# Gate attention's tiles 4 to 7 and the product Wo A in the tail of the first cross attention, and two projection banks in grouped attention

**Profile.** How to read it: one execution, slowest core, us unless ns; L and a number is a source line. 1 busy time by engine, 2 the same in 40 slices (tenths; PEclk the granted TensorE clock), 3 DMA queues, 4 the chain that set the end, 5 groups by cost and what they waited for, 6 DMA issues and landing times. The chain is left out here.

```text
span 3313.6 us, 57589 instructions
## 1 busy us (share of the span) xinstructions
PE 2990.0 (90%) x21843; PEld 1749.3 (53%) x21844; DVE 2117.8 (64%) x2708; ACT 1517.2 (46%) x2623; POOL 928.4 (28%) x1390
## 2 busy tenths in 40 slices
PE   7999979999899869999995999799999997979997
PEld 4444323333566548888884776222222225767775
DVE  4666679998455543544534445999999992651167
ACT  3232328777432233333332332399999985321132
POOL 3454432333200001112110355323333331001154
PEclk9999969999899989999997999799999997989999
DMA  3222535555300044545433123423333333349976
GB/s 121 76 84 87 148 89 142 159 160 157 117 31 12 3 143 121 157 123 165 133 119 114 46 83 90 117 88 97 92 97 101 95 102 99 107 144 374 388 238 175
DMA packets 371013, 413.55 MB, mean 125 GB/s; under 512 B 62561, under 2 KB 247393, under 8 KB 369506
## 3 DMA queue, kind: packets, MB, share of 16 engines
q1 hardware_dynamic: 214672, 253.56, 24.6%
q10 hardware_dynamic: 133538, 99.12, 9.7%
q0 software_dynamic: 22528, 57.19, 5.6%
HBM read 299.82 MB, written 108.92 MB: 123 GB/s over the span
## 5 line engine op out<-in xcount | busy, mean ns | idle before, releaser
L238 DVE TENSOR_REDUCE c_maxes<-c_s 128x2 f32<-128x1024 f32 x768 | 899.6, 1211 | 28.0 <-PE c_s L228 26.5
L523 ACT ACTIVATE c_probs<-c_st 128x512 f32<-128x512 f32 x1536 | 834.4, 597 | 161.2 <-PE c_st L445 149.0
L462 PE MATMUL c_o<-c_probs,c_v_aug 128*32 128x256 f32 x6144 | 496.1, 395 | 46.3 <-ACT c_o_raw L533 28.6
L228 PE MATMUL c_s<-c_k_st,c_q_st 48*128 48x512 bf16 (+1 forms) x1536 | 341.1, 441 | 39.5 <-DVE c_maxes L238 32.9
L445 PE MATMUL c_st<-c_q_st,c_k_st 51*128 51x512 bf16 (+1 forms) x1536 | 320.3, 393 | 7.0 <-DVE c_y L566 5.1
L228 PEld LDWEIGHTS c_s<-c_k_st,c_q_st 48*128 48x128 bf16 (+1 forms) x1536 | 99.8, 127 | 368.8 <-issue 243.0
L462 PEld LDWEIGHTS c_o<-c_probs,c_v_aug 128*32 128x32 f32 x6144 | 124.3, 108 | 317.0 <-issue 213.0
L3145 DVE TENSOR_TENSOR f_w_lo<-f_w_raw,f_w_hi 128x1536 fp32r<-128x1536 f32 x64 | 117.2, 1831 | 105.9 <-ACT f_w_hi L3066 105.9
L445 PEld LDWEIGHTS c_st<-c_q_st,c_k_st 51*128 51x128 bf16 (+1 forms) x1536 | 143.2, 126 | 56.8 <-issue 23.1
L3066 ACT ACTIVATE f_w_hi<-f_w_raw 128x1536 fp32r<-128x1536 f32 x64 | 95.2, 1488 | 90.9 <-PE f_out_ps L3016 61.8
L3212 POOL CAST f_parts<-f_ctx 128x512 bf16<-128x512 f32 x16 | 12.7, 796 | 440.2 <-DMA f_ctx<-in_ctx 440.2
(11 more groups left out here) (424 smaller groups left out, 5958.4 us busy)
## 6 DMA issues: line engine op xcount, KB each, us to landing
f_w_raw<-in_f_win ACTq DMA_DIRECT2D x94, 256.0 KB, 3.1
f_w_raw<-in_f_wup ACTq DMA_DIRECT2D x94, 256.0 KB, 3.4
f_w_raw<-in_f_wdown ACTq DMA_DIRECT2D x94, 256.0 KB, 3.6
c_o_dram<-c_o_raw SPq DMA_DIRECT2D x64, 256.0 KB, 2.6
f_x<-x_dram SPq DMA_DIRECT2D x48, 256.0 KB, 3.6
c_k_dram<-f_parts ACTq DMA_DIRECT2D x96, 128.0 KB, 2.6
c_q_dram<-a_parts SPq DMA_DIRECT2D x96, 128.0 KB, 2.5
c_q_st<-c_q_dram SPq DMA_DIRECT2D x128, 96.0 KB, 2.2
```

Of the source, the lines that this page charges most:

```text
L228: mm = nc.tensor.matmul(s1_ps[:, i, half, :], q_st[r:r + ROWS, s, i, tt * P:(tt + 1) * P], k_st[r:r + ROWS, s, i, :], start=True, stop=True)
L238: nc.vector.tensor_reduce(maxes[:, j % 2, :].rearrange("p (h r) -> p h r", h=2)[:, :, i * KT + tt], s1_ps[:, i, :, :], AX.X, ALU.max).then ...
L462: mm = nc.tensor.matmul(o_ps[32 * h:32 * h + 32, queries], v_aug[:, (j // NG) % NBS, st, head_of(j, h), :], probs[:, (st * 4 + i * 2 + hal ...
L523: nc.scalar.activation(probs[:, e % 8, :], st_ps[:, st_bank(j, e), :], ACT.Exp).then_inc(exp_done, 1)
```

**Starting point.**

| | us |
|---|---|
| median of 3 runs | 3331.52 (3330.3 to 3332.4) |
| the profiled execution | 3315.34 |
| its span, from the first instruction to the last | 3313.6 |
| PE busy in it | 2990.0 (90%) |
| DVE busy | 2117.8 (64%) |
| ACT busy | 1517.2 (46%) |
| POOL busy | 928.4 (28%) |

**Task.**

```python
x = _layernorm(x + _L0_attn_ref(x, Wq, Wk, Wv, Wo, b_out))        # causal, 32 query heads, 8 key/value heads
x = _layernorm(x + _L0_xattn_ref(x, ctx_2048, Wq, bq, ...))       # 8 heads over channels, keys and values from ctx
x = _layernorm(x + _L0_ffn_ref(x, ln1_w, ln2_w, Wq, Wk, Wv, Wo, A, B, W_in_base, W_up_base, W_down))

# inside _L0_ffn_ref
attn = _attention(_rmsnorm(hidden_states, ln1_w), Wq, Wk, Wv, Wo)  # causal, 16 heads of 32
mod = MOD_SCALE * jnp.tanh(attn @ A)                               # A: 512 x 16
h = _rmsnorm(residual, ln2_w)
gate_pre = h @ W_in_base.T + mod * (h @ A) @ B
```

**Change tried.** Two parts. First, the guest work grows: tiles 4 to 7 are loaded, scaled, transposed and split inside the cross attention's tail, and the product Wo A is made there as well. The statistics are taken for four tiles at once (`statistics(dve, 1)`, `more_power`, `scale`), the transposes go into banks of `sc_ps` and `o_ps` (`second_bank`), and DVE alone splits the tiles (`first_tile`). Loads move earlier in SP's list, and the gate attention's head loses all of this on PE, DVE, ACT, POOL and SP. Second, `proj_ps` of grouped attention gets a second bank; projections alternate between the two in their order on PE (`filled`, `turn_of`), and each waits only for the projection two before it.

```diff
+                    if lead:
+                        lead.more_power(pool)
                     normalize(B - 1, B - 1, B // 2 - 1)
...
             def sync_unit(self, sp, j):
                 if j == 7:
+                    for n in range(4, 8):
+                        load(sp, n)
                     store_h(sp, 0)
...
             def load_more(self, sp):
                 store_h(sp, 2)
                 store_h(sp, 3)
+                sp.dma_start(a_w[:, :, :], a_d).then_inc(w_ld[3], 16)
+                load_weights(sp, 3, wo_d)
                 for n in range(4, 8):
-                    load(sp, n)
+                    store_h(sp, n)
...
             def more_products(self, pe):
+                for n in range(4, 8):
+                    pe.wait_ge(rms_done, n + 1)
+                    for dk in range(DK):
+                        mm = nc.tensor.transpose(second_bank(n)[:, dk * P:(dk + 1) * P], x[:, n % 4, dk * P:(dk + 1) * P],
+                                                 ident[:, :])
+                    mm.then_inc(tr_full, 1)
                 for k in range(5, BLOCKS):
                     pe.wait_ge(qk_done, k - 1)
                     project(pe, k, k % 2)
+                pe.wait_ge(w_ld[3], 32)
+                for f in range(DK):
+                    for dk in range(DK):
+                        mm = nc.tensor.matmul(misc_ps[:, f * R:(f + 1) * R], w_raw[:, 1, dk, f * P:(f + 1) * P],
+                                              a_w[:, dk, :], start=(dk == 0), stop=(dk == DK - 1),
+                                              skip_group_check=True)
+                mm.then_inc(wo_a_full, 1)
...
             def logits(self, dve):
+                self.statistics(dve, 1)
                 self.first_weights(dve, 2)
+                self.scale(dve, 1)
 
             def weights_low(self, dve):
-                pass
+                for n in range(4, 8):
+                    self.first_tile(dve, n)
...
                     if b == 0:
                         pe.wait_ge(mask_ld, 16 * NMASK)
+                        pe.wait_ge(h_done, 8)
...
+                scores(0)
                 project_v(0)
-                transposes(4)
...
-                scores(0)
-                transposes(7)
                 project_first(4)
+                transpose_max(0)
                 project_second(4)
                 transposes(8)
                 pe.wait_ge(wo_a_done, 1)
-                transpose_max(0)
...
-        proj_ps = ph.ps(f"{tag}_proj", [P, N])
+        proj_ps = ph.ps(f"{tag}_proj", [P, 2, N])
...
                 def project_next_v(n):
-                    pe.wait_ge(raw_done, at(2, n) + 1)
+                    wait_bank_free(pe, NEXT_V, n)
```

More of the change, by code:

```diff
@@ L949, in take @@
                     take_qk(act, k)
+                act.wait_ge(wo_a_full, 1)
+                nc.scalar.activation(wo_a[:, :, :].rearrange("p f r -> p (f r)"), misc_ps[:, 0:DK * R], ACT.Copy
+                                     ).then_inc(wo_a_done, 1)
             def power(self, pool):
@@ L984, in vector_unit @@
                 if j == 5:
[L985 to L989, removed]
+                    self.statistics(dve, 0)
+                    self.scale(dve, 0)
                     self.first_weights(dve, 0)
@@ L1045, in _ @@
                     sp.dma_start(dst[:, :], src).then_inc(mask_ld, 16)
[L1046 to L1050, removed]
+                for n in range(8, 12):
+                    load(sp, n)
                 send_max(0)
@@ L1372, in _ @@
                 pool.wait_ge(const_ld, 16 * NCONST)
-                for n in range(4, B):
-                    pool.wait_ge(mean_done, n - 3)
-                    if n > 4:
+                for n in range(8, B):
+                    pool.wait_ge(mean_done, n - 7)
+                    if n > 8:
                         pool.wait_ge(rms_done, n)
@@ L1508, in at, with bank_of, wait_bank_free @@
             return place[kind, n]
+        NEXT_V, VALUES = 3, 4
+        filled = [(0, 3), (VALUES, 0)] + [(0, k) for k in blocks_of(0)]
+        for b in range(B):
+            filled += [(2, b), (NEXT_V, b)]
+            filled += [(VALUES, values_of(b + 1))] * (values_of(b + 1) > 0)
+            filled += [(0, k) for k in blocks_of(b + 1)]
+            filled += [(1, b - 2)] * (b >= 2)
+        filled += [(1, B - 2), (1, B - 1)]
+        turn_of = {what: n for n, what in enumerate(filled)}
+        def bank_of(kind, n):
+            if kind == 0 and n < BLOCKS:
+                return (proj_ps[:, 0, :], o_ps[:, :], misc_ps[:, :])[n % 3]
+            return proj_ps[:, turn_of[kind, n] % 2, :]
+        def wait_bank_free(pe, kind, n):
+            turn = turn_of[kind, n] - 2
+            if turn < 0:
+                return
+            kind, n = filled[turn]
+            if kind == NEXT_V:
+                pe.wait_ge(next_v_done, n + 1)
+            elif kind == VALUES:
+                pe.wait_ge(v_done, 2 * (n + 1))
+            else:
+                pe.wait_ge(raw_done, at(kind, n) + 1)
         def wait_x_free(eng, n):
@@ L1631, in project @@
                     else:
-                        pe.wait_ge(raw_done, at(0, k))
-                        pe.wait_ge(v_done, 2 * ((k + 2) // BLOCKS))
-                        if k >= AT_FIRST:
-                            pe.wait_ge(next_v_done, next(b for b in range(B) if k in blocks_of(b + 1)) + 1)
+                        wait_bank_free(pe, 0, k)
                     for t, (w, a) in enumerate(((w_hi, x_hi), (w_lo, x_hi), (w_hi, x_lo))):
                         for dk in range(DK):
-                            mm = nc.tensor.matmul(first_bank(k)[:, :], w[:, dk, columns(k)], a[:, g % 2, dk, :],
+                            mm = nc.tensor.matmul(bank_of(0, k), w[:, dk, columns(k)], a[:, g % 2, dk, :],
                                                   start=(t == 0 and dk == 0), stop=(t == 2 and dk == DK - 1))
@@ L1874, in take_v @@
                             v_pad[:, g % 2, :, half:KV:2, C * half:C * half + C],
-                            proj_ps[:, :].rearrange("p (n h a c) -> p n h a c", n=4, a=2, c=C)[:, :, :, half, :], ACT.Copy
+                            bank_of(VALUES, g).rearrange("p (n h a c) -> p n h a c", n=4, a=2, c=C)[:, :, :, half, :], ACT.Copy
                         ).then_inc(v_done, 1)
@@ L3463, in power, with more_power @@
                 pass
+            def more_power(self, pool):
+                pass
             def more_products(self, pe):
```

124 lines of the change are left out of this document (48 added, 76 removed).

**Effect.** Run time went down by 1.0%.

The changed kernel took 3294.4 us in the median of seven executions (3290.1 to 3310.9), the kernel before, on the same chip, 3332.4 us (3323.4 to 3341.7). The ratio is 0.9897 with an interval of 0.9872 to 0.9923, so 26 to 43 us less. Two later series gave 0.9885 (0.9854 to 0.9915) and 0.9890 (0.9853 to 0.9928). The forecast was 3304.4 us with a range of 3300 to 3318: the sign is right, the gain is larger than the range allows. The profiled execution took 3301.9 us (span 3300.1), 7.5 us more than the median, where the profiled execution of before lay 16.2 us under its median.

The account below looks back on a forecast made before the run. PE was taken to set the pace in grouped attention, and its path through the seam to cost 52.5 us. Gains of 12.4 + 14.7 = 27.1 us gave 3331.5 - 27.1 = 3304.4 us, own range 3301 to 3310, cases held 3300 to 3318.

Parts of the forecast that it names:

- The second bank: Grouped attention: project_next_v no longer waits for ACT's copy of the keys, 0.78 us in each of 16 steps, -12.4 us.
- The seam: Cross attention's last projection (L476) to the last matmuls of scores_t(0) in gate attention: 37.75 us instead of 52.5, -14.7 us.
- transposes, L476 and three blocks: Start of the seam: 16 transposes 2.0 us, then L476 and three projection blocks as before, 9.3 us.
- copy, barrier and masks: Seam after Wo A: ACT's copy 0.4 us, then 4.15 us until the masks that scores(0) needs have landed.
- a clock that stays low: Rival: low clock from Wo A to scores_t(0) costs 13.5 us, seam gains only 1.2 us; 3317.9 us, chance 0.12.
- One sign that was named for "right": Cross attention's end: L476 stays within 2 us of its old distance to the weight work.
- The slip of o_norm: POOL's last o_norm ahead of L476, slowed by DVE's work beside it: between 0 and 2.8 us, taken as 1.0.
- The sum: Whole kernel: 12.4 us from the bank plus 14.7 us from the seam, 27.1 us less.
- The distance of the medians: Timed runs' median lay 16.2 us above the profiled execution of 3315.3 us; assumed unchanged after the change.
- The bank gives nothing: Rival in grouped attention: add_max or project_o waits instead, only the seam counts; 3316.8 us, chance 0.12.
- both: Rival: the bank gives nothing and the clock stays low through gate attention's head; 1.2 us gained, 3330.3 us, chance 0.05.
- slower: Rival: low clock goes on into gate attention's loop for some 68 us, ending 6.7 us above the old time; chance 0.05.

Follow-up runs that it names:

- gate_alone: Kernel before with only gate attention's tiles 4 to 7 and Wo A moved into the cross attention's tail, no second bank; median 3312.5 us, ratio 0.9961.
- after_again: The changed kernel, unchanged, timed and profiled again; median 3295.0 us, ratio 0.9885 to the kernel before.

**Why the prediction was wrong, step by step.**

**The second bank** is the step that failed. "The 0.78 us go in every step: -12.4 us" takes the idle column for the price of the wait. The mechanism was right (the wait goes, m_row and o_norm are in time, the row maxima's 20.6 us stay), the size was not: 1.05 us in each of 16 steps, 16.8 us, and with what the first three steps gave beyond that 18.4 to 19.7 us over the profiles. The bounds "12.4 us at most" had the same fault. The trace of before had the distance: 1.90 us from the start of the keys' projection to that of the values, where the keys' two matmuls are shown as 1.12 us. The 0.96 us that are left without the wait stand only in the profiles after; the trace of before gave a reason not to call 12.4 us a bound, but not the 1.05 us.

**The seam** came close. From L476 on, the terms without the slip gave 36.75 us; the first profile has 38.48:

```
                                     forecast   profile after
transposes, L476 and three blocks      11.3     13.7   (871.21 to 884.92)
Wo A                                    3.5      3.64
copy, barrier and masks                 4.55     4.02  (888.56 to 892.58)
scores(0)                               3.9      3.82  (892.58 to 896.40)
project_v(0) and ACT's copy             4.3      4.22  (896.40 to 900.62)
from project_first(4) to the maxima     9.2      9.07  (900.62 to 909.69)
```

One term is off: PE was idle for 4.16 us before L476, and L476 and the transposes ran at 0.52. The prediction had looked for the low clock behind the barrier only, where it came as foreseen. The rival of a clock that stays low did not happen. One sign that was named for "right" failed too: L476 was to keep its distance to the weight work within 2 us, and from the start of g_w_lo it is 4.52 us (866.69 to 871.21) instead of 7.49 (863.22 to 870.71), since the statistics that are new on DVE stand ahead of it (862.38 to 865.52).

**The slip of o_norm** was taken as 1.0 us, for work of DVE beside POOL. o_norm itself ran in 1.25 us; it was POOL's root ahead of it that took 3.08 us beside DVE's weight work, and o_norm follows it without a pause. From the issue of the reciprocals' load (865.00 in both profiles) to L476 that made 6.21 us instead of 5.71. The Trainium skill's rule of the locked port pair (SBUF — State Buffer, Who interferes with whom) puts the whole of one instruction on the engine that comes later. It fits the root, which started 0.11 us behind g_w_lo and takes 1.05 us without that neighbour. It fits o_norm as well, though not as the prediction used it: o_norm started first, by 0.05 us, and the later one is DVE's scaling, 2.67 us where the same four rows took 1.68 in the earlier trace rows:

```profile
869.91 2.67 DVE L1015 TENSOR_SCALAR g_x<-g_x,g_first_rstd 128x512 f32<-128x512 f32 x4 [0.92 <-POOL g_first_rstd L986]
```

(These tiles all lie in SBUF. The traces have no POOL row on a PSUM bank; of the three engines that the first section names together, only DVE and ACT have such rows.) The larger part of the 1.5 to 2.6 us by which L476 came later behind its predecessor lies in the store of o, 2.4 us in the first profile, which the prediction did not have. POOL's wait for it, before and after:

```profile
857.20 0.64 POOL L641 DMA_DIRECT2D c_sums<-c_o_dram  x1 [2.85 <-DMA c_o_dram<-c_o_raw]
```

```profile
857.45 0.64 POOL L641 DMA_DIRECT2D c_sums<-c_o_dram  x1 [5.23 <-DMA c_o_dram<-c_o_raw]
```

DVE kept up as foreseen: c_y (873.35) starts when L476 is done, and the last split tile ends at 885.9, before Wo A ends at 888.56.

**The sum.** From the profiles' rows, in the mean: -19.2 us in grouped attention, +2.2 us ahead of the last L476, -14.4 us behind it, together -31.4 us where the prediction had -27.1. These are the places that the change touches. The two stretches that are left have the same work on PE in both kernels: from the first L228 to the last L476 but one the profiles after took 8.9 us more in the mean, with the spell above in two of three, and behind the first row that adds the maxima 5.4 us less. So the spans of the five profiles differ by 27.9 us in the mean, and that this is close to the forecast's 27.1 is luck: a gain that was larger and a loss that was not foreseen. The three ratios allow 24 to 49 us. The 4 to 7 us by which the medians differ more than the 31.4 are not placed: between executions of one kernel the clock alone moves more. At the start of the cross attention, for instance, all fourteen profiles have 0.50 from 460 to 480, and from the first L228 to the first L476 it took 104.8 and 106.7 us before, 107.5, 104.2 and 113.2 after.

**The distance of the medians** was the second fault. "I know of no reason why that distance should change" took one profiled execution as 16 us better than its kernel's median by a fixed amount. A second profile of the same kernel took 3332.0 us against a median of 3332.3, and the first of the changed kernel lay 7.5 us above its median. The lower bound of 3300 us left no room for that, with the timed runs of before spread over 3313 to 3358 us in the later series.

**The other rivals.** "The bank gives nothing", "both" and "slower" are out. The Trainium skill's report of a kernel that gained nothing from double-buffered PSUM (TensorE: Matmul & The Clock Gate, HAM oscillation) doesn't carry over: here the wait was on the path.

**What to carry to other kernels.**

Price a wait of PE by the distance from start to start with and without it, not by the idle time shown: here 1.05 us for 0.78. Before a forecast is set against a median, take a second profile of the unchanged kernel, and ask which of its stages differ. A load that is moved ahead in a queue can hold up a small store behind it whose consumer stands in order on another engine; look for the first wait that it lengthens.

**What the runs showed of the hardware.**

After a pause of PE of 2.35 us the clock stayed at 0.50 for some 30 us although PE was busy in every window. The Trainium skill (TensorE: Matmul & The Clock Gate, Part 1: The HAM clock gate) says that activity releases the throttle; the windows from 772 to 800 don't agree. In `gate_alone` a pause of 2.82 us at the same place was followed by 0.76, 0.50 and 0.88 in three windows of 4 us and then 1.00, in `after_again` one of 0.96 us by none. Worked out from the windows of 4 us, the time at 0.50 was 31, 27, 7, 10, 10 and 20 us behind pauses of 2.35, 2.70, 2.82, 2.88, 3.07 and 1.60 us: it does not grow with the pause, and what sets it stays open.
